# The last segment's bias: from a matmul of ones to a ScalarE copy into PSUM, with two loads moved

**Profile.** How to read it: one execution, slowest core, us unless ns; L and a number is a source line. 1 busy time by engine, 2 the same in 40 slices (tenths; PEclk the granted TensorE clock), 3 DMA queues, 4 the chain that set the end, 5 groups by cost and what they waited for, 6 DMA issues and landing times.

```text
span 118.5 us, 1963 instructions; the slowest of 8 cores (117.6 to 118.5 us)
## 1 busy us (share of the span) xinstructions
PE 110.6 (93%) x581; PEld 93.5 (79%) x581; DVE 81.7 (69%) x150; ACT 60.7 (51%) x101; POOL 8.7 (7%) x17
## 2 busy tenths in 40 slices
PE   4948999999999999999999999999999999999960
PEld 3727888879987787987878978879887789888950
DVE  0369999763999929897249788079785097757572
ACT  3152686679926675258272465480753752275040
POOL 4023200600000000000000000000000000000630
PEclk9999999999999999999999999999999999999998
DMA  1798950000003530015300225100245000254404
GB/s 13 212 268 293 241 129 6 0 3 0 0 0 119 153 82 6 19 69 179 87 0 6 91 94 138 34 0 0 89 127 140 7 0 0 91 168 97 181 21 157
DMA packets 9660, 9.83 MB, mean 83 GB/s; under 512 B 1201, under 2 KB 7089, under 8 KB 9650
## 3 DMA queue, kind: packets, MB, share of 16 engines
q1 hardware_dynamic: 9074, 9.19, 25.4%
q0 software_dynamic: 144, 0.26, 1.3%
q10 hardware_dynamic: 432, 0.26, 0.9%
HBM read 6.04 MB, written 3.67 MB: 82 GB/s over the span
## 4 chain that ended last, share of the span: by engine, by line
PE 86%; DVE 4%; DMA 3%; issue 2%; ACT 1%; POOL 1%; DVEq 1%; SPq 0%; ACTq 0%; POOLq 0%
PE ps_r L314 12%; PE ps_r L315 12%; PE ps_r L316 12%; PE ps_h L316 7%; PE ps_h L315 7%; PE ps_h L314 7%; PE ps_r L402 5%; PE ps_h L402 5%; PE ps_a L315 4%; PE ps_a L316 4%; PE ps_a L314 4%; DMA x_in<-dram_x 3%; PE ps_r L389 2%; PE ps_a L368 1%; PE ps_t L357 1%
## 5 line engine op out<-in xcount | busy, mean ns | idle before, releaser
L315 PE MATMUL ps_r<-a_lo,mat_hi 128*128 128x512 f32 x40 | 15.9, 397 | 0.0
L314 PE MATMUL ps_r<-a_hi,mat_hi 128*128 128x512 f32 x40 | 15.9, 397 | 0.0
L316 PE MATMUL ps_r<-a_hi,mat_lo 128*128 128x512 f32 x40 | 15.8, 395 | 0.0
L845 DVE TENSOR_TENSOR nat_lo<-moved,nat_hi 128x512 fp32r<-128x512 f32 x8 | 5.3, 690 | 14.0 <-ACT nat_hi L656 13.9
L614 ACT ACTIVATE a_hi<-ps_a 128x512 fp32r<-128x512 f32 x12 | 7.0, 603 | 14.8 <-PE ps_a L316 14.8
L636 ACT ACTIVATE z<-ps_r,bias_z 128x512 f32<-128x512 f32 x12 | 8.2, 688 | 9.8 <-PE ps_r L316 9.4
L622 ACT ACTIVATE r<-ps_r,bias_r 128x512 f32<-128x512 f32 x12 | 8.1, 687 | 6.9 <-PE ps_r L316 5.5
L314 PE MATMUL ps_a<-mat_hi,nat_hi 128*128 128x256 f32 x40 | 11.3, 283 | 0.0
L316 PE MATMUL ps_a<-mat_hi,nat_lo 128*128 128x256 f32 x40 | 11.3, 282 | 0.0
L315 PE MATMUL ps_a<-mat_lo,nat_hi 128*128 128x256 f32 x40 | 11.3, 281 | 0.0
L801 DVE TENSOR_TENSOR rh<-r,hT 128x512 f32<-128x512 f32 x12 | 8.2, 687 | 3.0 <-ACT r L622 3.0
(11 more groups left out here) (137 smaller groups left out, 254.0 us busy)
## 6 DMA issues: line engine op xcount, KB each, us to landing
bounce<-blocks SPq DMA_DIRECT2D x10, 256.0 KB, 2.1
moved<-bounce SPq DMA_DIRECT2D x38, 64.0 KB, 2.3
w_nat<-dram_w SPq DMA_DIRECT2D x2, 512.0 KB, 8.9
u_nat<-dram_u SPq DMA_DIRECT2D x2, 256.0 KB, 7.9
x_in<-dram_x SPq DMA_DIRECT2D x1, 512.0 KB, 10.3
dram_out<-y_out SPq DMA_DIRECT2D x1, 512.0 KB, 3.4
dram_out<-y_out SPq DMA_DIRECT2D x3, 128.0 KB, 1.9
x_in<-dram_x SPq DMA_DIRECT2D x2, 128.0 KB, 3.6
```

Of the source, the lines that this page charges most:

```text
L314: pe.matmul(dst, st_hi, mv_hi, start=first, stop=False, skip_group_check=True)
L315: pe.matmul(dst, st_hi, mv_lo, start=False, stop=False, skip_group_check=True)
L316: return pe.matmul(dst, st_lo, mv_hi, start=False, stop=last, skip_group_check=True)
L845: nc.vector.tensor_tensor(chunk(nat_lo[q], k), moved_chunk(q, k), chunk(bits(nat_hi[q][:]), k), ALU.subtract).then_inc(nat_split, 1)
```

**Timings so far.**

| What | us |
|---|---|
| median of three runs (range) | 120.44 (120.4 to 121.5) |
| profiled execution, its time | 120.32 |
| its span on the slowest core | 118.5 |
| TensorE busy, share of the span | 110.6, 93% |
| VectorE busy, ScalarE busy | 81.7 (69%), 60.7 (51%) |
| granted TensorE clock, mean by core | 0.992 to 1.000 |
| waits of TensorE in the whole span | 1.7 + 1.4 + 0.5, all before 11.4 us |
| ScalarE idle before each of the last three tanh, ended by TensorE | 0.33 |
| issue to landing: the accumulating DMA of W3 | 6.0 |
| issue to landing: the two U loads (lowest, median, highest) | 5.6, 7.9, 10.2 |
| a 256 KB write to the bounce buffer, a 64 KB read of it | 2.1, 2.3 |
| bytes moved, slices 4 to 10 of 40 (from 8.9 us, 2.96 us each) | 293, 241, 129, 6, 0, 3, 0 GB/s |

**Reference program.**

```python
h = maximum(layernorm(x), 0)                       # x: 32 x 256 x 256
for _ in range(3):
    a = einsum('nm,bmd->bnd', adj, h)
    av = concatenate([a, a], axis=-1)
    z = sigmoid(av @ w3.T + b3 + h @ u3.T + bu3)
    r = sigmoid(av @ w4.T + b4 + h @ u3.T + bu3)
    hv = tanh(av @ w5.T + b5 + (r * h) @ u5.T + bu5)
    h = (1 - z) * h + z * hv
out = x + h
```

**Change tried.** The bias of the last segment is no longer a product. The two bias rows are loaded onto all 128 partitions by a broadcasting DMA, which SyncE issues after the moves of segment 1; before, they were loaded onto one partition at the start. VectorE adds them twice, side by side, at the end of segment 4. ScalarE copies that tile into the two PSUM regions of the blocks, ahead of `r` of the last segment, and all products then accumulate on top. The region of blocks 2 and 3 becomes the second half of `ps_a`'s banks. The third block's products go ahead of the turns of `z` on TensorE. U5's load on SyncE waits until the accumulating DMA of W3 has landed. The operations that rounded and split the bias row are gone.

```diff
-        bias_rows = sb("bias_rows", [1, 2, D])
-        bias_row = sb("bias_row", [1, D])
-        bias_hi_lo = sb("bias_hi_lo", [P, D], F32R)
+        bias_rows = sb("bias_rows", [P, 2, D])
+        bias_twice = sb("bias_twice", [P, 2, D])
...
-            return (ps_h if i < 2 else ps_a)[:, i % 2, 0:D]
+            return ps_h[:, i, 0:D] if i < 2 else ps_a[:, i % 2, D:2 * D]
...
             sp.dma_start(x_in[1][:], x[1]).then_inc(x1_loaded, 16)
+            sp.wait_ge(w_summed["w3"], 16)
             sp.dma_start(u_nat["u5"][:], weights["u5"]).then_inc(loaded["u5"], 16)
-            sp.dma_start(bias_rows[:], bias_rows_in).then_inc(loaded["rows"], 16)
...
                 move_in(s, 1, range(BP) if s < LAST - 1 else range(BP // 2))
+                if s == 1:
+                    sp.dma_start(bias_rows[:], bias_rows_in.broadcast_to([P, 2, D])).then_inc(loaded["rows"], 16)
...
-            nc.gpsimd.memset(bits(bias_hi_lo[:]), 0.0).then_inc(bias_zero, 1)
...
-            pe.wait_ge(bias_split, 1)
             def first_hv(i):
-                pe.matmul(ps_hv_nat(i), ones[:, 0:P], bias_hi_lo[:], start=True, stop=False, skip_group_check=True)
+                pe.wait_ge(bias_in_psum, i // 2 + 1)
                 for k in range(KC):
                     natural_product(i, W5, a_hi, a_lo, k, False)
             first_hv(0)
             z_product(LAST)
             first_hv(1)
+            first_hv(2)
             for k in range(KC):
                 pe.wait_ge(z_ready, KC * LAST + k + 1)
                 for i in range(RB):
                     t = pe.transpose(ps_z_nat(i)[:, k * P:(k + 1) * P], z[:, k, i * P:(i + 1) * P], ident[:])
             t.then_inc(z_turned, 1)
-            first_hv(2)
             first_hv(RB - 1)
...
                 if s == 1:
                     copy_turned(1, range(GB))
-                    act.wait_ge(bias_row_ready, 1)
-                    act.wait_ge(bias_zero, 1)
-                    nc.scalar.activation(bias_hi_lo[0:1, :], bias_row[:], ACT.Copy).then_inc(bias_hi_ready, 1)
                 if s < LAST:
                     round_state(s - 1)
+                if s == LAST:
+                    act.wait_ge(hv_ready, KC * LAST)
+                    act.wait_ge(bias_twice_ready, 2)
+                    nc.scalar.activation(ps_h[:, :, 0:D], bias_twice[:], ACT.Copy).then_inc(bias_in_psum, 1)
+                    act.wait_ge(a_split, KC * SEGS)
+                    nc.scalar.activation(ps_a[:, :, D:2 * D], bias_twice[:], ACT.Copy).then_inc(bias_in_psum, 1)
                 make_r(s)
...
-            dve.wait_ge(loaded["rows"], 16)
-            nc.vector.tensor_tensor(bias_row[:], bias_rows[:, 0], bias_rows[:, 1], ALU.add).then_inc(bias_row_ready, 1)
...
-                if s == 1:
-                    dve.wait_ge(bias_hi_ready, 1)
-                    nc.vector.tensor_tensor(bias_hi_lo[BK:BK + 1, :], bias_row[:], bits(bias_hi_lo[0:1, :]),
-                                            ALU.subtract).then_inc(bias_split, 1)
...
                     split_natural(s - 1)
+                if s == LAST - 1:
+                    dve.wait_ge(loaded["rows"], 16)
+                    for i in range(2):
+                        nc.vector.tensor_tensor(bias_twice[:, i], bias_rows[:, 0], bias_rows[:, 1],
+                                                ALU.add).then_inc(bias_twice_ready, 1)
```

More of the change, by code:

```diff
@@ L131, in gnn_kernel @@
         ones_ready = sem("ones_ready")
-        bias_zero = sem("bias_zero")
         w_summed = {k: sem(f"{k}_summed") for k in ("w3", "w4", "w5")}
@@ L137, in gnn_kernel @@
         bias_ready = sem("bias_ready")
-        bias_row_ready = sem("bias_row_ready")
-        bias_hi_ready = sem("bias_hi_ready")
-        bias_split = sem("bias_split")
+        bias_twice_ready = sem("bias_twice_ready")
+        bias_in_psum = sem("bias_in_psum")
         stats_ready = sem("stats_ready")
```

**Forecast.** The prediction took TensorE to bound the last segment, its matmuls following one another without a wait. Sum: 120.44 - 0.48 = 119.96 us, all other terms free; predicted 119.95 us, range 119.4 to 120.7.

**Effect.** The kernel now needs 0.64% less time.

| What | before | after |
|---|---|---|
| median of 20 runs each, us | 120.75 | 120.24 |
| ratio, 95% interval | | 0.9936 (0.9917 to 0.9955) |
| TensorE, first matmul of the last aggregation to its last matmul, mean of 8 cores, us | 16.43 | 15.94 |
| last matmul to the end of the last result on VectorE, us | 1.68 on every core | 1.80 to 1.87 (second profile: 1.84 to 2.10) |
| time less the longest core's span, median, us | 1.85 | 1.54 |

The ratio is 0.77 us of 120.75 (0.54 to 1.00 us by the interval). The medians are of all 20 runs and differ by less, 0.51 us (0.42%); the ratio is of fast runs alone, and of the last three experiments and the runs of the kernel before beside them (121.9 us), where the granted clock of one die was lower (0.960 to 0.997), only the time less the longest span is used.

The account below looks back on a forecast made before the run.

Parts of the forecast that it names:

- the main term: Last segment, TensorE: removing four bias matmuls of 0.12 us each takes 0.48 us directly off the end.
- Four bias matmuls at 0.12 us each, 0.48 us off the end.: Last segment, TensorE: each removed matmul starts 0.12 us before the next instruction, so TensorE gains 0.48 us.
- ScalarE's two copies of the bias into PSUM fit into its idle time before the last `r`.: Last segment, ScalarE: two copies, nearest row 0.60 us, over at about 103.2, fit into 2.20 us idle before 103.97.
- VectorE's two sums take 0.7 us, and the idle time before the first remainder takes nearly all of it up.: VectorE before the last segment's first a_lo: sums of 0.7 us together, nearly all absorbed by 0.63 us of idle time.
- the 101.61 of the forecast: Last segment: the time in us at which TensorE was said to need the tile that VectorE's sums push back.
- The load of U5, held until the accumulating DMA of W3 has landed, takes 3 to 4 us and is in time.: Early stage: U5, issued at about 17.7 instead of 6.2 us, lands in 3 to 4 us, before its rounding at 22.29.
- The rival of 121.7 us: Early stage: late U5 takes 7.9 us to land, TensorE stands still about 1.7 us; chance of over 1% slower 0.06.
- "Moving the third block ahead of the turns of z only swaps order: nothing that reads the turned z is needed before the tanh.": Last segment, TensorE: the third block's new place was claimed to be free, with no term in the sum.
- "The smaller operations on the bias leave engines that do not set the end.": Bias row's small operations: removing them was claimed to change nothing at the end, with no term in the sum.

Follow-up runs that it names:

- second profile: The full change, unaltered, run and profiled again beside other experiments; ratio to the kernel before 0.9933 (0.9906 to 0.9961).
- the last three experiments: The full change with memset, early bias-row load or three bias-row operations put back, one at a time; time less longest span 1.51 to 1.61, 1.74 to 1.78, 1.88 to 1.90 us.

**Why the main term held, and which steps did not.**

The main cause of the measured gain is that TensorE, which sets the end, has four matmuls less in its last stretch, those of ones times the bias tile: 0.49 us. From the first matmul of the last aggregation to the last matmul it took 16.43 us before and 15.94 us after. With these four issued twice in the old kernel it took 16.91 us and the time rose by 0.23% (0.05 to 0.42). With the bias moved and the load of U5 left where it was, the time fell by 0.37% (0.14 to 0.59). A second part of the gain, 0.31 us, lies outside the cores' spans; its cause is not known.

Point by point:

- *Four bias matmuls at 0.12 us each, 0.48 us off the end.* Right: 0.49 us. The price was read from the distance of two starts (104.42 to 104.54) and not from the 0.28 us of the row; four times 0.28 would have given 1.1 us.
- *ScalarE's two copies of the bias into PSUM fit into its idle time before the last `r`.* Right: 0.60 us each, as estimated from the rounding of the same shape, and 0.71 us of the 2.20 us are left.
- *VectorE's two sums take 0.7 us, and the idle time before the first remainder takes nearly all of it up.* Right: 0.75 us, and TensorE waits for none of the remainders of the last segment. TensorE's first product with that remainder stood at 101.84 in the old kernel; the 101.61 of the forecast is the product with the rounded part, just before it.
- *The load of U5, held until the accumulating DMA of W3 has landed, takes 3 to 4 us and is in time.* Right, and mostly quicker: issued at 15.5 to 18.2 us instead of 6.2, it landed 2.5 to 3.4 us later on the sixteen cores of two profiles and made TensorE wait at U5's first product on none. Put into the old kernel alone it left the time at 1.0001 (0.9972 to 1.0031). Whether it adds anything to the full change is not told apart: 0.9963 (0.9941 to 0.9986) without it, 0.9933 (0.9906 to 0.9961) with it. The rival of 121.7 us, a landing as slow as the earlier U loads, did not come: those had landed among the other loads, and this one nearly alone (93 GB/s in its 3 us, of which its own 256 KB are 88). The 7.9 us of that rival are the midpoint of two loads, of 5.6 us and, for U5 itself, 10.2 us.
- *"Moving the third block ahead of the turns of z only swaps order: nothing that reads the turned z is needed before the tanh."* This step failed. The turned `z` feeds VectorE's `zh_less_h`, that feeds GpSimd's four `kept` (the part of the output without `hv`), and VectorE's four results, each `kept` plus `z` times `hv`, come last. With the turns one block later, `zh_less_h` begins at most 3.49 us before the last matmul, where it began 3.67 to 4.44 us before it; GpSimd is then still at work when VectorE wants its first result, and that result takes 0.68 to 0.94 us instead of 0.41 (second profile, all eight cores), ending 0.28 us behind GpSimd's last operation. VectorE is the tail's engine from there on: the last result ends 1.85 us after the last matmul on most cores and not 1.68. With the old order put back in the full change it was 1.68 us again on six of eight cores; on the two others `zh_less_h` was late (3.4 us) behind moved rows. The price is 0.17 us of the span on most cores; the times are too few to show it (0.9922 (0.9907 to 0.9936) with the old order, 0.9933 with the new).
- *"The smaller operations on the bias leave engines that do not set the end."* So they do within the spans, but the forecast put the whole at nothing, and outside the spans there was more: the time less the longest span fell from 1.85 to 1.54 us, 0.31 us that no row of the spans shows. Neither the held load (1.85 us alone), nor the number of matmuls (1.84 us doubled), nor four more semaphores (1.84 us) makes it, and with GpSimd's memset of the old bias tile put back the 0.31 us stayed away (1.51 to 1.61 us). With the three operations on the old bias row (sum, rounding, remainder) put back on VectorE and ScalarE they returned (1.88 to 1.90 us, three runs), and in part with the early load of the bias rows onto one partition (1.74 to 1.78 us, two runs). Why is open.

So the sum is 0.49 + 0.31 - 0.17 = 0.63 us, against 0.77 us measured (0.54 to 1.00; 0.51 us by the medians of all runs) and 0.48 us forecast. That 119.95 us stood so near to 120.24 us is in part luck: the two terms that the forecast lacked have opposite signs, and the level of the old kernel was 0.3 us higher in 20 runs (120.75) than in the three (120.44) from which the forecast set out.

VectorE and GpSimd held each other up in the traces. The result, with both inputs in SBUF, was held from 112.78 until GpSimd's end at 113.19 and ended 0.27 us later, while the product just ahead of it, with one input in PSUM, took its usual 0.42 us beside GpSimd; on a core where a result came just ahead of a `kept`, the `kept` took 0.91 us instead of 0.73. The lock between the two is told by the Trainium skill, "SBUF — State Buffer", section "Who interferes with whom": an instruction of VectorE with two inputs in SBUF contends with one of GpSimd that reads SBUF, and the one that comes second is blocked until the other ends. The traces agree, in both directions.

**What to carry to other kernels.**

Price a matmul on a full TensorE by the distance of two starts, and ask of each one in the last stretch whether an engine with idle time there can do its work; here a ScalarE copy into PSUM ahead of the products replaced a product with ones. Both PSUM regions had been written by products before in this kernel; no run here tries a region that had not. When an order is swapped, follow every reader down to the last store, through engines that look idle: a side chain of GpSimd that ends later can hold VectorE at the very end. And keep the time and the longest span side by side, because small edits can move the difference by as much as 0.31 us, beside the 0.49 us of the four matmuls.

**What was not expected of the hardware.**

- One operation of VectorE with both inputs in SBUF was held up by GpSimd: it took up to 0.96 us instead of 0.41, and where the two were read side by side it ended 0.27 to 0.29 us behind GpSimd's operation.
- The time outside the cores' spans is near to constant for one program (1.80 to 1.90 us in the old kernel, 1.50 to 1.69 in the new) and differs between programs that do almost the same: 1.74 to 1.78 us with the early load of the bias rows put back, 1.88 to 1.90 with the three operations on the bias row.
